# Two feed-forward stages on one core: the first tile's norm, the other tiles' norms, and layer 0's weights and tables move

## The chip, the cores and the metric

The kernel runs on 1 core of a Trainium2 chip. The time is that of one execution on the device, in microseconds (us), the median of 3 runs: 2131.41 us before (2131.36 to 2134.28). The engines are named as in the profile: PE (matrix products), PEld (its weight loads), DVE (vector), ACT (scalar, activation functions), POOL (GpSimd) and SP (which here only issues DMAs). Each engine runs its own list of instructions in order and waits on semaphores.

## The reference

Four blocks run one after the other on x with 4 sequences of 1024 tokens and 128 channels, all fp32: a gated linear attention ("attn_a", which opens and ends with a layer norm), a feed-forward network ("ffn"), a causal softmax attention ("attn_b"), and the same ffn again. x is added to the result of each. The ffn gets `layernorm(x)` and runs two layers; each is:

```
h = shift_token(x)                 # channels 64..127 come from the token before
q, k, v = split(h @ wqkv)          # 8 heads of 64
q, k = l2norm(q) * qs, l2norm(k) * ksc
q, k = rotary_xpos(q, k)           # cos/sin tables times a scale per position
o = local_attention(q, k, v)       # windows of 64, each looks at itself and the one before
x = x + o @ wo
h = layernorm(shift_token(x)) * lg + lb
a, g = split(h @ w1 + b1)
x = x + (a * gelu(g)) @ w2 + b2
```

The scales qs and ksc can be multiplied into the rotary tables, lg into w1 and lb @ w1 into b1, once for all tokens; the kernel does all three.

## The kernel before, in words

x lives in SBUF as `X`, channels on the 128 partitions, 4 x 1024 tokens along a row. A feed-forward stage (`ffn_stage`, called with stage 0 and stage 1) cuts the tokens into 8 tiles t of 128 for each of the 4 sequences b. A step i of its loop (`STEPS`, from -2) works on several of these at once: the q, k, v products of item i+2 (item x is layer x // 32, tile x // 4 % 8, sequence x % 4), the turning of q and k of item i+1, the scores and exponentials of item i, the turning of the probabilities of item i-1, and probabilities times values of item i-2. From step 5 the MLP part of a finished tile is spread over later steps (`mlp_at`). Each engine's order is the order in which the code is written, step by step; nothing reorders it, and a semaphore wait holds all that follows on that engine.

Before the layers, x is normed tile by tile, 512 tokens (128 of each sequence) at once: PE multiplies with `centre` (L367), ACT squares (L632), PE multiplies with `mean` (L376), ACT takes Ln (L638) and Exp (L640), DVE multiplies (L757) into `Y`. The shifted input `H1` of a tile is then made by two DMAs from `Y` (L300, L301), one for the lower 64 channels, one for the upper 64 a token late. The q and k products are L404, v is L413.

The opening of the stage before: SP issues the loads of layer 0's Wqkv, scales, rotary tables and masks (L285 to L288), then `H1` of tiles 0 and 1, then W1, B1, COLS, Wo. Tiles 0, 1 and 2 are normed ahead of the loop. Tiles 3 to 7 are normed in steps 0 to 4 (`norm_at`): centre on PE right behind the q, k products, square on ACT ahead of the exponentials, mean on PE behind the scores, Ln and Exp at the end of ACT's step, and the DVE product at the very start of DVE's next step. POOL clears `KT` and `Voff` (L903, L904), multiplies the scales into layer 0's tables (L909, L913), and after step 2 into layer 1's tables, in both stages. In step -1, PE multiplies W1 with lb (`fold_bias`, L385), and ACT multiplies W1 with lg (`fold_gain`, L645).

In a step DVE works in this order: reciprocal L812 of the sums of the exponentials, rotary products L824 and L827 of item i+2, `QK` times the inverse norms L843 of item i+1, maximum of the scores L849, copy of turned probabilities L872, sum of squares L882, copy of turned keys L894. POOL has the product L927 of item i-1, the sum L933 of the rotary parts and the power L939 (-1/2) of item i+2. ACT has the square L706 and the copy of v L717, 8 exponentials L655, the copy of turned q L738. PE turns probabilities in L458 and q and k in L423; L608 is the product with Wo.

In attn_a, SP's last DMA is issued at 12.8 us, DVE's first convolution (L1379, three instructions with both inputs in SBUF, 3.92 us together) starts at 32.8 us, and POOL's first instruction, a product (L1050), at 52.4 us. In attn_b the heads are done in 16 groups, one every 26 us or so (32 half outputs, L1989, from 980.9 to 1391.4 us); in each SP loads the operands of the group three ahead, 1 MB, and issues small DMAs for the next group.

## Time and profile before

| what | before |
|---|---|
| median of 3 runs | 2131.41 us |
| the profiled execution, its own time | 2133.41 us |
| its span, first to last instruction | 2131.7 us |
| PE busy, share of the span | 93% |
| DVE busy | 84% |
| ACT busy | 64% |
| POOL busy | 58% |
| mean granted PE clock | 0.978 of full |
| attn_a | 0 to 165.4 us |
| ffn, stage 0 | from 165.4 us |
| ffn, stage 1 | from 1403.6 us to the end |

The profile is that of one execution. Busy times overlap between engines. A granted clock of 1.00 is 2.4 GHz, 0.50 is 1.2 GHz.

### The profile page before, as it was taken

The numbers are of one execution on the slowest core, as the hardware profiler recorded it, in microseconds if no ns is written. First come the engines' busy times: TensorE is split into PE (matmuls) and PEld (weight loads), VectorE is DVE, ScalarE is ACT, GpSimd is POOL, SyncE is SP. The second block draws the span as 40 slices with busy tenths as digits, with TensorE's granted clock in tenths as the row PEclk, the third lists the DMA queues.
The fourth block names the chain that finished last, engine by engine and source line by source line (L and its number), as shares of the span: only waits on it lengthen the run. The fifth ranks groups of instructions, "written<-read, shape, count | busy, mean of one in ns | idle before, by whom it ended". The sixth has DMA issues, their size and how long they took to land. (4 is left out here: it accounts for less than half of the span.)

```text
span 2131.7 us, 45589 instructions
## 1 busy us (share of the span) xinstructions
PE 1978.8 (93%) x17020; PEld 1089.2 (51%) x17020; DVE 1786.3 (84%) x2375; ACT 1371.8 (64%) x3443; POOL 1235.2 (58%) x599
## 2 busy tenths in 40 slices
PE   6586899999999999799999999967999999999997
PEld 2233555555555555345544444334555555555554
DVE  6986799999999998458888888547999999999994
ACT  8455567667666666336777767745667666666664
POOL 0216877877777776435122222257887777877771
PEclk9799999999999999999999999989999999999999
DMA  2003211211211111141322222032211111121111
GB/s 65 0 1 103 59 39 36 46 39 34 46 41 36 36 41 26 56 139 64 94 52 52 52 52 52 15 83 64 46 41 33 44 41 36 40 49 44 39 38 31
DMA packets 85489, 101.38 MB, mean 48 GB/s; under 512 B 13520, under 2 KB 60568, under 8 KB 83224
## 3 DMA queue, kind: packets, MB, share of 16 engines
q1 hardware_dynamic: 82840, 96.77, 18.1%
q8 instruction: 138, 2.26, 0.4%
q10 hardware_dynamic: 2432, 1.70, 0.3%
q14 instruction: 79, 0.65, 0.1%
HBM read 33.94 MB, written 10.49 MB: 21 GB/s over the span
## 5 line engine op out<-in xcount | busy, mean ns | idle before, releaser
L939 POOL TENSOR_TENSOR ffn_RN<-ffn_SS,ffn_mhalf 128x16 f32<-128x16 f32 x128 | 372.5, 2910 | 268.5 <-DVE ffn_SS L885 268.1
L933 POOL TENSOR_TENSOR ffn_QK<-ffn_T 128x1024 f32<-128x1024 f32 x128 | 421.5, 3293 | 20.0 <-DVE ffn_T L827 19.8
L655 ACT ACTIVATE ffn_PB<-ffn_s,ffn_NM 128x128 f32<-128x128 f32 x1024 | 361.2, 387 | 102.5 <-DVE ffn_NM L849 102.1
L2087 DVE TENSOR_REDUCE attn_b_NX<-attn_b_s 128x1 f32<-128x512 f32 (+3 forms) x608 | 364.6, 656 | 60.9 <-PE attn_b_s L1788 58.3
L2005 ACT ACTIVATE attn_b_PT<-attn_b_s 128x1024 f32<-128x1024 f32 (+1 forms) x320 | 284.0, 939 | 122.1 <-PE attn_b_s L1822 121.8
L706 ACT ACTIVATE ffn_SQ<-ffn_w 128x1024 f32<-128x1024 f32 x128 | 131.2, 1025 | 307.2 <-DVE ffn_T L827 306.9
L927 POOL TENSOR_TENSOR ffn_PB<-ffn_PB,ffn_RDEN 128x1024 f32<-128x1024 f32 x128 | 243.7, 1904 | 25.3 <-DVE ffn_RDEN L812 25.3
L404 PE MATMUL ffn_w<-ffn_Wqkv,ffn_H 128*128 128x512 f32 x512 | 245.9, 603 | 11.8 <-ACT ffn_SQ L706 4.7
L843 DVE TENSOR_TENSOR ffn_QK<-ffn_QK,ffn_RN 128x1024 f32<-128x1024 f32 x128 | 246.8, 1928 | 1.4 <-POOL ffn_RN L939 0.3
L655 ACT ACTIVATION_READ_ACCUMULATOR ffn_PB<-ffn_s,ffn_NM 128x1 f32 x1024 | 231.5, 226 | 0.0
L1788 PE MATMUL attn_b_s<-attn_b_KS,attn_b_QS 62*128 62x512 f32 (+3 forms) x768 | 223.0, 404 | 0.6 <-DVE attn_b_NX L2087 0.5
L872 DVE COPY ffn_PT<-ffn_w 128x1024 f32<-128x1024 f32 x128 | 156.2, 1220 | 73.0 <-PE ffn_w L458 73.0
L479 PE MATMUL ffn_m<-ffn_HN,ffn_W 128*114 128x512 f32 x360 | 189.3, 608 | 2.0 <-ACT ffn_G L690 2.0
L1822 PE MATMUL attn_b_s<-attn_b_QS,attn_b_KS 64*128 64x512 f32 (+3 forms) x768 | 171.4, 388 | 3.8 <-DMA attn_b_QS<-attn_b_MT 2.2
L824 DVE TENSOR_TENSOR ffn_T<-ffn_w,ffn_rope 128x1024 f32<-128x1024 f32 x128 | 154.3, 1205 | 19.8 <-PE ffn_w L404 19.7
L1841 PE MATMUL attn_b_o<-attn_b_PT,attn_b_VQ 128*32 128x512 f32 (+3 forms) x1536 | 164.9, 502 | 0.2
L827 DVE TENSOR_TENSOR ffn_T<-ffn_w,ffn_rope 128x512 f32<-128x512 f32 x256 | 163.7, 681 | 0.0
L474 PEld LDWEIGHTS ffn_w<-ffn_PT,ffn_Voff 128*64 128x64 f32 x2048 | 106.9, 137 | 106.0 <-issue 98.3
L849 DVE TENSOR_REDUCE ffn_NM<-ffn_s 128x8 f32<-128x1024 f32 x128 | 155.3, 1213 | 3.4 <-PE ffn_s L446 3.1
L404 PEld LDWEIGHTS ffn_w<-ffn_Wqkv,ffn_H 128*128 128x128 f32 x512 | 94.9, 192 | 121.2 <-issue 82.3
L882 DVE TENSOR_REDUCE ffn_SS<-ffn_SQ 128x16 f32<-128x1024 f32 x128 | 154.6, 1208 | 2.2 <-ACT ffn_SQ L706 2.2
L458 PEld LDWEIGHTS ffn_w<-ident,ffn_PB 128*128 128x128 f32 x1024 | 116.3, 142 | 76.2 <-issue 57.9
(257 smaller groups left out, 3772.3 us busy)
## 6 DMA issues: line engine op xcount, KB each, us to landing
ffn_Voff<-ffn_Vcur SPq DMA_DIRECT2D x248, 128.0 KB, 2.3
ffn_H<-ffn_Y SPq DMA_DIRECT2D x64, 128.0 KB, 2.5
ffn_H<-ffn_U SPq DMA_DIRECT2D x64, 128.0 KB, 2.5
attn_b_QS<-attn_b_qk_parts SPq DMA_DIRECT2D x64, 128.0 KB
attn_b_KS<-attn_b_qk_parts SPq DMA_DIRECT2D x64, 128.0 KB
attn_b_qk_parts<-attn_b_RP SPq DMA_DIRECT2D x6, 1024.0 KB, 9.7
ffn_rope<-in_ffn_rope_dram SPq DMA_DIRECT2D x4, 1024.0 KB, 8.1
attn_b_rope<-attn_b_OS SPq DMA_DIRECT2D x252, 16.0 KB
```

Of the source, the lines that this page charges most:

```text
L404: last = pe.matmul(w0_ps[:, c, :], H1[:, g % 2, b, :], Wqkv[:, l, c, :], start=True, stop=True)
L479: pe.matmul(mlp_bank(g, half, j), W1[:, g // NT, half, j, :], HN[:, :], start=True, stop=True)\
L655: last = act.activation(PB[:, x % 2, e, p, :], s_ps[:, e, p * P:(p + 1) * P], ACT.Exp, bias=NM[:, x % 2, e, p:p + 1], accum_out=DEN[:, x % ...
L843: dve.tensor_tensor(qk, qk, RN[:, x % 2, :].unsqueeze(2).broadcast_to([P, 2 * NH, DH]), ALU.mult)\
L927: pool.tensor_tensor(probs_x, probs_x, by, ALU.mult).then_inc(normed, 1)
L933: pool.tensor_tensor(QK[:, x % 2, :, :, :].rearrange("p c q k -> p (c q k)"), T1[:, :, :, :].rearrange("p c h k -> p (c h k)"), T2[:, :, : ...
L939: pool.tensor_tensor(RN[:, x % 2, :], SS[:, x % 2, :], mhalf[:, :], ALU.pow).then_inc(rnorm, 1)
L1788: last = pe.matmul(bank[:, q * width:(q + 1) * width], QS[rows, m % RING, pr, i * P:(i + 1) * P], KS[rows, m % RING, pr, c * 512:c * 512 + ...
L1822: last = pe.matmul(bank[par][:, q * w:(q + 1) * w], KS[rows, n % RING, first + q, j * P:(j + 1) * P], QS[rows, n % RING, first + q, lo:hi] ...
L1841: last = pe.matmul(o_ps[VCOLS * g:VCOLS * (g + 1), lo - half * 512:512], VQ[:, n % 2, g, j, :], PT[:, (n * NPIECE + s) % PRING, g, 0:hi - ...
L2005: act.activation(out, bank, ACT.Exp).then_inc(probs, 1)
L2087: dve.tensor_reduce(at, bank, AX_X, ALU.max, negate=True).then_inc(s1_read, 1)
```

## The change

- **First tile.** It is normed in two halves of 256 columns (`first_centred`, `first_square`, `first_meaned`, `first_rstd`). DVE writes each half straight into the shifted `H1` (`first_input`: lower 64 channels, then the upper 64 a column late, 2 instructions a half), and afterwards into `Y` (`first_out`). The two DMAs of tile 0 are gone, and q, k of items 0 and 1 wait for the first half only.
- **Other tiles.** EARLY is 4: tiles 1 and 2 are normed in step -2, tile 3 in step -1, tiles 4 to 7 in steps 0 to 3. In steps 0 to 3 the centre product stands behind the turned probabilities, the mean product behind the turned q and k, Ln and Exp at the start of ACT's next step, and the DVE product behind the rotary products of DVE's next step.
- **Layer 0's weights and tables.** Wqkv of layer 0, its rotary tables and the scales live in one buffer, `early`, that all stages share. attn_a loads them (SP, behind its own weights), and its POOL multiplies the scales into the tables ahead of its own work. attn_b uses the buffer for `TA` and `TB` and, in groups 3 to 7, loads Wqkv and the finished tables again with 5 DMAs.
- **Folding.** `fold_bias` moves from step -1 to step 4, `fold_gain` to steps 4 and 5, and both are done in stage 0 only; so is the scaling of layer 1's tables. Stage 0 writes W1, B1 and both layers' tables to DRAM in step 6 (6 DMAs) and stage 1 loads them.
- **Clearing.** POOL clears one slice of `KT` and half of `Voff`.

```diff
@@ sync, stage opening
-            sp.dma_start(Wqkv[:, 0, :, :], d["wqkv"][0]...).then_inc(s_qkv, 16)
-            sp.dma_start(QS[:, :, :, :], d["scales"]...).then_inc(s_rope, 16)
-            sp.dma_start(rope[:, 0, :, :, :, :], d["rope"]...).then_inc(s_rope, 16)
+            sp.dma_start(masks[:, :, :, :], d["band"]).then_inc(s_masks, 16)
...
-            shifted_input(0)
-            shifted_input(1)
+            (W1, B1 from saved in stage 1; COLS; Wo)
+            shifted_input(1)
...
+                if i == 6 and stage == 0:
+                    sp.wait_ge(s_w1, DEPTH)
+                    sp.dma_start(saved["w1"], W1[:, :, :, :, :]).then_inc(s_kept, 16)
+                    sp.wait_ge(s_folded, 1)
+                    sp.dma_start(saved["b1"], B1[:, :, :, :]).then_inc(s_kept, 16)
+                    sp.wait_ge(s_scaled, 3)
+                    for l in range(DEPTH):
+                        for w in range(2):
+                            sp.dma_start(saved["rope"][:, l, w], rope[l][:, w, :, :, :]).then_inc(s_kept, 16)
@@ tensor
-            norm_centre(0)
-            norm_centre(1)
-            norm_mean(0)
-            norm_mean(1)
-            norm_centre(2)
-            norm_mean(2)
+            for h in range(2):
+                first_centred(h)
+            for h in range(2):
+                first_meaned(h)
             for i in STEPS:
...
                     project_qk(i + 2)
-                if norm_at(i) is not None:
-                    norm_centre(norm_at(i))
+                if i == -2:
+                    norm_centre(1)
+                    norm_centre(2)
...
                     project_v(i + 2)
+                if i == -2:
+                    norm_mean(1)
+                    norm_mean(2)
+                if i == -1:
+                    norm_centre(3)
+                    norm_mean(3)
...
                     score(i)
-                if i == -1:
-                    fold_bias()
-                if norm_at(i) is not None:
-                    norm_mean(norm_at(i))
...
                     turn_probs(i - 1)
+                if norm_at(i) is not None:
+                    norm_centre(norm_at(i))
...
                     turn(i + 1)
+                if norm_at(i) is not None:
+                    norm_mean(norm_at(i))
+                if i == NT - EARLY and stage == 0:
+                    fold_bias()
@@ scalar
             for i in STEPS:
+                if norm_at(i - 1) is not None:
+                    norm_rstd(norm_at(i - 1))
...
-                if norm_at(i) is not None:
-                    norm_rstd(norm_at(i))
-                if i == -1:
-                    fold_gain()
+                if i == -2:
+                    norm_rstd(1)
+                    norm_rstd(2)
+                if i - (NT - EARLY) in range(DEPTH) and stage == 0:
+                    fold_gain(i - (NT - EARLY))
@@ vector
+            def first_input(h):
+                ...
+                dve.wait_ge(n_rstd, h + 1)
+                dve.tensor_tensor(H1[low, 0, bs, :], centred[low], rs[low], ALU.mult).then_inc(h1_made, 1)
+                dve.tensor_tensor(H1[high, 0, bs, 1:P], centred[high, :, 0:P - 1], rs[high, :, 0:P - 1], ALU.mult)\
+                   .then_inc(h1_made, 1)
...
             for i in STEPS:
-                if norm_at(i - 1) is not None:
-                    norm_out(norm_at(i - 1))
...
                     last.then_inc(roped, 1)
+                if norm_at(i - 1) is not None:
+                    norm_out(norm_at(i - 1))
+                if i == -1:
+                    norm_out(2)
@@ attn_a, sync and gpsimd
+            for b in range(2, NB):
+                sp.wait_ge(s_x[b], 16)
+            sp.dma_start(keep["scales"], ...).then_inc(s_tables, 16)
+            sp.dma_start(keep["rope0"], ...).then_inc(s_tables, 16)
+            sp.dma_start(keep["wqkv0"], ...).then_inc(s_early, 16)
...
+            pool.wait_ge(s_tables, 16 * 2)
+            pool.tensor_tensor(rope0[:, 0, :, :, :], rope0[:, 0, :, :, :], over(by), ALU.mult)
+            for h in range(2):
+                ...
+                pool.tensor_tensor(rope0[:, 1, :, :, a], rope0[:, 1, :, :, a], over(by[:, :, c]), ALU.mult)
@@ attn_b, sync
+                if 3 <= n < 6:
+                    sp.wait_ge(lower, 2 * NB)
+                    sp.dma_start(keep["wqkv0"][:, n - 3, :], ...).then_inc(s_early, 16)
+                if 6 <= n < 8:
+                    sp.dma_start(keep["rope0"][:, n - 6, :, :, :], saved["rope"][:, 0, n - 6]).then_inc(s_early, 16)
```

## Rows read from the trace of the kernel before

**Rows 1.** Stretches: from:to, length, busy of each engine (instructions), granted clock, DMA share, GB/s.

```profile
259.00:300.00 41.00, 39.10 (x387) 23.26 (x386) 37.49 (x46) 27.75 (x89) 32.65 (x13) 1.00 0.18 40
1403.58:1414.60 11.02, 6.14 (x12) 1.95 (x12) 2.17 (x5) 6.91 (x10) 7.15 (x7) 1.00 0.86 244
1414.60:1428.70 14.10, 11.17 (x44) 6.70 (x45) 9.52 (x11) 3.61 (x6) 11.95 (x6) 0.79 0.37 103
```

**Rows 2.** Instructions in order of time, opening of stage 1: start, duration, engine, line, tiles, idle before.

```profile
1404.89 0.60 ACT L632 ACTIVATE ffn_SQ<-ffn_s 128x512 f32<-128x512 f32 x1
...
1405.54 1.12 PE L376 MATMUL ffn_m<-ffn_SQ,mean 128*128 128x512 f32 x2
...
1406.70 0.69 ACT L638 ACTIVATE ffn_RS<-ffn_m,eps 128x512 f32<-128x512 f32 x1 [0.48 <-PE ffn_m L376]
...
1408.08 0.69 DVE L757 TENSOR_TENSOR ffn_Y<-ffn_s,ffn_RS 128x512 f32<-128x512 f32 x1 [4.32 <-ACT ffn_RS L640]
...
1414.61 2.61 PE L404 MATMUL ffn_w<-ffn_Wqkv,ffn_H 128*128 128x512 f32 x4 [2.84 <-DMA ffn_H<-ffn_Y]
```

**Rows 3.** The same view, opening of stage 0.

```profile
165.44 3.75 PE L367 MATMUL ffn_s<-X,centre 128*128 128x512 f32 x4 [4.98 <-PEq L949]
...
176.00 1.98 PE L404 MATMUL ffn_w<-ffn_Wqkv,ffn_H 128*128 128x512 f32 x4 [0.40 <-DMA ffn_H<-ffn_Y]
```

**Rows 4.** The same view, PE alone: where the q, k products of steps start.

```profile
189.49 2.36 PE L404 MATMUL ffn_w<-ffn_Wqkv,ffn_H 128*128 128x512 f32 x4
220.53 1.98 PE L404 MATMUL ffn_w<-ffn_Wqkv,ffn_H 128*128 128x512 f32 x4 [0.44 <-DVE ffn_PT L872]
235.94 3.03 PE L404 MATMUL ffn_w<-ffn_Wqkv,ffn_H 128*128 128x512 f32 x4
258.95 1.88 PE L404 MATMUL ffn_w<-ffn_Wqkv,ffn_H 128*128 128x512 f32 x4
...
1428.73 3.62 PE L404 MATMUL ffn_w<-ffn_Wqkv,ffn_H 128*128 128x512 f32 x4
1450.65 1.96 PE L404 MATMUL ffn_w<-ffn_Wqkv,ffn_H 128*128 128x512 f32 x4 [0.49 <-issue]
1462.35 1.98 PE L404 MATMUL ffn_w<-ffn_Wqkv,ffn_H 128*128 128x512 f32 x4 [0.44 <-DVE ffn_PT L872]
1477.58 1.98 PE L404 MATMUL ffn_w<-ffn_Wqkv,ffn_H 128*128 128x512 f32 x4
1500.24 1.88 PE L404 MATMUL ffn_w<-ffn_Wqkv,ffn_H 128*128 128x512 f32 x4
```

**Rows 5.** The same view, DVE from step 1 into step 2 of stage 1.

```profile
1453.37 0.69 DVE L757 TENSOR_TENSOR ffn_Y<-ffn_m,ffn_RS 128x512 f32<-128x512 f32 x1 [0.89 <-ACT ffn_RS L640]
...
1454.09 1.18 DVE L824 TENSOR_TENSOR ffn_T<-ffn_w,ffn_rope 128x1024 f32<-128x1024 f32 x1
...
1456.37 1.45 DVE L843 TENSOR_TENSOR ffn_QK<-ffn_QK,ffn_RN 128x1024 f32<-128x1024 f32 x1
```

**Rows 6.** The same view, step 3 of stage 1: POOL's table scaling and what it meets.

```profile
1466.59 2.38 POOL L909 TENSOR_TENSOR ffn_rope<-ffn_rope,ffn_QS 128x1024 f32<-128x1024 f32 x1
...
1467.40 2.65 DVE L843 TENSOR_TENSOR ffn_QK<-ffn_QK,ffn_RN 128x1024 f32<-128x1024 f32 x1
...
1468.92 3.47 POOL L913 TENSOR_TENSOR ffn_rope<-ffn_rope,ffn_QS 128x512 f32<-128x512 f32 x2
...
1474.29 1.97 PE L458 MATMUL ffn_w<-ident,ffn_PB 128*128 128x128 f32 x8 [3.10 <-POOL ffn_PB L927]
```

**Rows 7.** Costliest groups of the page: busy, mean ns of one, idle before.

```profile
L706 ACT ACTIVATE ffn_SQ<-ffn_w 128x1024 f32<-128x1024 f32 x128 | 131.2, 1025 | 307.2 <-DVE ffn_T L827 306.9
```

**Rows 8.** Instructions in order of time: the bias fold of stage 0.

```profile
184.31 2.47 PE L385 MATMUL ffn_m<-ffn_COLS,ffn_W 128*114 128x1 f32 x24
```

**Rows 9.** DMA issues by tile: count, KB each, us from issue to landing.

```profile
ffn_rope<-in_ffn_rope_dram SPq DMA_DIRECT2D x4, 1024.0 KB, 8.1
...
attn_b_qk_parts<-attn_b_RP SPq DMA_DIRECT2D x6, 1024.0 KB, 9.7
```

More of the change, by code:

```diff
@@ L403, in project_qk @@
                 for c in range(2):
-                    last = pe.matmul(w0_ps[:, c, :], H1[:, g % 2, b, :], Wqkv[:, l, c, :], start=True, stop=True)
+                    last = pe.matmul(w0_ps[:, c, :], H1[:, g % 2, b, :], Wqkv[l][:, c, :], start=True, stop=True)
                 last.then_inc(qk_mm, 1)
@@ L573, in _ @@
                     pe.wait_ge(hn, g + 1)
-                    if g % NT == 0:
+                    if g % NT == 0 and stage == 0:
                         pe.wait_ge(s_w1, g // NT + 1)
+                    elif g == 0:
+                        pe.wait_ge(s_mlp_w, 16 * 3)
                     if g < LAST:
@@ L895, in _ @@
                                     w1_ps[:, 1, :].rearrange("p (q h c) -> p q h c", q=NPAIR, h=2)).then_inc(kt, 1)
-                if i == -1:
+                if i < 0:
+                    norm_out(3 if i == -1 else 1)
+                if i == NT - EARLY and stage == 0:
                     fold_bias()
@@ L984, in attn_a_stage @@
         s_tap = sem("tap")
+        first = keep["first"]
+        s_early, s_tables = sem("early"), sem("tables")
         xt, xe, n_centred, n_squared, n_var, n_ln, n_rstd, n_out = (
@@ L1044, in _ @@
         def _(pool):
+            pool.wait_ge(s_tables, 16 * 2)
+            rope0, by = keep["rope0"], keep["scales"][:, 0, :, :]
+            over = lambda a: a.unsqueeze(1).broadcast_to([P, NT] + list(a.shape[1:]))
+            pool.tensor_tensor(rope0[:, 0, :, :, :], rope0[:, 0, :, :, :], over(by), ALU.mult)
+            for h in range(2):
+                a, c = slice(32 * h, 32 * h + 32), slice(32 - 32 * h, 64 - 32 * h)
+                pool.tensor_tensor(rope0[:, 1, :, :, a], rope0[:, 1, :, :, a], over(by[:, :, c]), ALU.mult)
             for n in range(NU):
```

226 lines of the change are left out of this document (150 added, 76 removed).

## The prediction

> **What bounds the kernel now.** I read the stretches first: where is PE not full? In the steady part PE is busy 39.10 of 41.00 us, four steps of 10.25 us, at clock 1.00 [rows 1]. In the opening of stage 1 it is busy 6.14 of 11.02 us, and in the two steps that follow 11.17 of 14.10 at clock 0.79. So the steady part is PE's, and the change leaves it as it is; what can be won lies between a stage's start and about step 6, twice. The instructions in order of time then name what PE waits for. Stage 1 starts at 1403.63 us and its first q, k product at 1414.61, released by the DMA into H1 [rows 2]; stage 0 starts at 165.44 and gets there at 176.00 [rows 3]. The starts of the same product, once a step, give the pace [rows 4]: steps 0 to 3 take 31.0 us in stage 0 and 33.6 in stage 1, step 3 alone 15.4 and 15.2, steps 4 and 5 together 23.0 and 22.7. All of it is on the path, as each step's product waits for the step before.
>
> **The first tile.** Before, 10.56 and 11.0 us pass to the first product. After, the chain starts with ACT's square at 1.3 us: the 512-column centre product was read 1.26 us after its start [rows 2], at once behind ACT's table load (1.28 us in both stages), so half a product doesn't let it begin earlier. A half instruction I price from two sizes: ACT takes 0.60 at 512 columns [rows 2] and 1.03 at 1024 [rows 7], so 0.21 less at 256: square 0.39, Ln 0.48, Exp 0.46 (Ln and Exp together fill the 1.38 between 1406.70 and 1408.08). The mean takes 1.16 from its start to Ln at 512 columns; half of its two passes of about 0.43 falls away, so 0.73. DVE takes 0.69 at 512 and 1.18 at 1024, so 0.44 at 256, two of them. With 0.05 for each hand-over: 1.3 + 0.39 + 0.05 + 0.73 + 0.48 + 0.46 + 0.88 + 0.1 = 4.4 us. Stage 1 gains 11.0 - 4.4 = 6.6. Stage 0 opens at half the clock (two centre products take 3.75 us, [rows 3]), so the half centres end 1.8 us after the start and the mean takes 1.15: about 4.9, with products at half speed behind it; gain 5.6. Together **12.2**. That Wqkv and tables lie in SBUF already is what lets this chain count: before, the tables landed 8.1 us after issue [rows 9], and would be late next. Clearing less on POOL is worth nothing, as POOL had no work before the first rotary parts. In steps -2 and -1 PE now has the centres and means of tiles 1 to 3 (3 x 1.7 us), in gaps in which it waited for ACT and DVE; I traced both steps with the rows' durations and get 13.7 us where the rows give 13.5 and 14.1 (176.00 to 189.49, 1414.61 to 1428.73). Counted **0**, bounds -3 (PE at half clock, where they no longer fit) and +1.
>
> **Steps 0 to 2.** Before, DVE's step starts with the norm product, which waits for Exp (0.89 idle, [rows 5]), which stands behind Ln, the copy of q and all exponentials. So the rotary product starts at 1454.09, 3.44 us after the q, k product of 1450.65 that feeds it, where 2.0 would do. After, it waits only for that product and for the reciprocal. The new loop, from one q, k product to the next: product 2.0, rotary parts 2.3 (1454.09 to 1456.37), square 1.03, turned probabilities 1.0 (1.97 at half clock, [rows 6]), centre 0.9, turning of q and k 1.0, mean 0.9, hand-overs 0.3: 9.4 us. The hand trace of DVE, ACT and POOL beside it gives 9.5: ACT's square of the norm now waits for a centre that comes late and holds the exponentials by about 0.6 us, which still fits. Step 0 has no probabilities to turn and takes 8.2. Steps 0 to 2 are thus 8.2 + 9.5 + 9.7 = 27.4 against 31.0 and 33.6: **3.6** and **6.2**. Bounds: 0 (the held exponentials give all of it back) and, as POOL is busy 32.65 us in four steady steps [rows 1], thus 8.2 in each, at most 1.2 us a step more.
>
> **Step 3.** POOL's scaling of layer 1's tables is 2.38 + 3.47 = 5.85 us, and the probabilities behind it make PE wait 3.10 us [rows 6]. Stage 0 keeps it: 15.4 stays, **0**. Stage 1 drops it: 15.2 becomes 9.6, **5.6** (bounds 3.1 and 6.7).
>
> **Steps 4 and 5.** The norm of tile 7 leaves step 4; in stage 0 the bias fold, 2.47 us of PE [rows 8], comes in where PE turns q and k, and two ACT products of 0.8 us. Before, the fold lay in a wait of step -1. By hand 20.5 us in stage 1, 21.5 in stage 0 (the fold half hidden behind POOL, still late from step 3): **2.2** and **1.5** of 22.7 and 23.0. Bounds 0 and 3.5 each.
>
> **DVE against POOL.** L843 took 1.45 us beside a POOL sum that began later, and 2.65 when it began inside L909 [rows 5, 6]. With shorter steps it meets POOL more often. I take 0.4 us for each of 4 steps: **-1.6**, bounds -5 and 0. The Trainium skill, page "SBUF — State Buffer", section "Who interferes with whom", says that a DVE instruction with two SBUF inputs is blocked for the whole of a POOL instruction that reads SBUF and began first, and that one with a single SBUF input is not. Row and rule agree here: L909 ends at 1468.97, and 1.2 us behind that is 1470.2, where L843 ended at 1470.05. By the rule the norm product (one input in PSUM) is free to move and L843 alone pays; the sum would be the same.
>
> **The moved loads.** In attn_a SP issues 3 DMAs behind its last one of before (12.8 us), and nothing is queued behind them. At 8.1 us for the tables they land near 23 us and POOL scales to about 29, by 5.85 us of work [rows 6]; its own first work was at 52 us. In attn_b SP issues 5 DMAs of 256 or 512 KB behind the load of a group; at 8.1 us for 1 MB both are through after 12 us of a group's 26, before the small DMAs that the next group waits for. Stage 0's 6 DMAs to DRAM in step 6 are 2.7 MB, at 9.7 us per MB 26 us [rows 9]; the next transfer that a step waits for is H2 in step 10, some 38 us on. All **0**; together the lower bound is -6 (below) and the upper 0.
>
> Sum: 12.2 + 3.6 + 6.2 + 5.6 + 2.2 + 1.5 - 1.6 = 29.7, say 30 us. Against the profiled execution's 2133.4 that is 2103.4; that execution lies 2.0 above the median, so the median forecast is **2101.4 us**.
>
> **Rivals.**
> - *Spreading gives nothing back.* In each of steps 0 to 3 the square of the norm stands ahead of the exponentials on ACT and waits for a centre product behind the turned probabilities, which wait for POOL. For it: 0.6 us a step are lost already in my trace, and POOL's 8.2 us a step leave it 1.3. Against it: the loop closes over PE, not over ACT. Then only 12.2 + 5.6 - 1.6 = 16.2: 2115.2.
> - *The scaling in attn_a meets the convolution.* attn_a's three L1379 start at 32.8 us and have both inputs in SBUF, like L843. If the tables land after 27 us, up to 5.85 us of them are held on DVE's path: 2107. Against it: the 8.1 us.
> - *Slower: the copies to DRAM hold SP's queue.* H2 of step 10, in order behind 26 us of stores, is late from a transfer of 38 us on; the kernel is slower than before only from 38 + 30 = 68 us, that is 2.7 MB at under 40 GB/s, where the rows give 105. If they took 75 us: 2138.
> - *The opening doesn't do what it says,* because q and k of item 0 wait for something else (masks, W1, a clock at half through steps -2 to 0). Half clock costs about 1 to 3 us a stage: 2105, and with the first tile's gain gone altogether 2113.
>
> **How the numbers follow.** Chances: the forecast with its bounds 0.66, spreading gives nothing 0.14, attn_a's collision 0.08, the opening 0.08, no difference 0.02, slower 0.02. The forecast's own range is 2094 (each of some 12 steps 0.6 us quicker) to 2109; with the first rival it reaches to 2115. I give 2093 to 2115. This kernel's runs tell 0.2% (4.3 us) from no change. All cases but the last two are faster by more than that: faster 0.96, same 0.02, slower 0.02.
>
> **What would show it.** The first L404 product 4.4 us after the start of stage 1 and about 5 after that of stage 0; its pace 9.5 in steps 1 and 2 and 15 in step 3 of stage 0, 9.6 in step 3 of stage 1; the steady four steps at 41.0; attn_a still 165.4 us long and attn_b as long as before. Wrong: ACT's norm square with an idle time of over 1 us ahead of the exponentials in steps 1 to 3; L1379 over 1.4 us each; PE's centre or turned probabilities waiting for DVE; an H2 transfer late in step 10.

## The result and the profile after

The changed kernel takes **2114.19 us** (median of 4 runs, 2112.15 to 2119.32) against 2131.93 of the kernel before on the same chip: ratio **0.9911**, 95% interval 0.9891 to 0.9931, so about 19 us faster. The forecast was 30 us, or 2101.4 us; the time lies inside the range given (2093 to 2115) but outside the likeliest case's own (2094 to 2109). The profiled execution took 2112.15 us, span 2110.4 us.

All starts below are counted from the first memset of a feed-forward stage (165.55 and 1400.04 us, before 165.40 and 1403.59); a step runs from its q, k product to that of the next step; "item 8" is the q, k product that opens step 6, up to which the opening was forecast.

| us | stage 0 before | after | stage 1 before | after |
|---|---|---|---|---|
| start to first product | 10.60 | 4.88 | 11.02 | 4.88 |
| steps -2, -1 | 13.49 | 16.47 | 14.12 | 17.04 |
| steps 0, 1, 2 | 31.04 | 27.57 | 33.62 | 26.14 |
| step 3 | 15.41 | 17.75 | 15.23 | 9.38 |
| steps 4, 5 | 23.01 | 25.40 | 22.66 | 20.92 |
| start to item 8 | 93.55 | 92.07 | 96.65 | 78.36 |

Stage 1 gives 18.3 us, stage 0 only 1.5: 19.8 together, which is the whole result to within what the rest of the program varies by from one execution to the next. The stretches of the changed kernel (from:to, length, busy of PE, its weight loads, DVE, ACT and POOL with their instructions, granted clock, DMA share, GB/s), which answer to [rows 1]:

```profile
170.40:186.90 16.50, 13.30 (x33) 5.98 (x33) 13.04 (x16) 8.67 (x14) 7.63 (x3) 0.90 0.23 56
214.50:257.60 43.10, 34.88 (x307) 22.94 (x306) 29.61 (x36) 22.92 (x78) 29.59 (x13) 0.84 0.12 27
257.60:298.60 41.00, 39.28 (x387) 23.42 (x386) 37.62 (x46) 27.54 (x88) 32.01 (x13) 1.00 0.36 108
...
1400.50:1404.90 4.40, 3.35 (x8) 1.76 (x7) 0.85 (x3) 3.31 (x7) 2.34 (x2) 0.50 0.76 225
1404.90:1422.00 17.10, 13.90 (x33) 6.16 (x34) 13.05 (x16) 8.60 (x14) 7.64 (x3) 0.87 0.22 53
1422.00:1478.40 56.40, 50.60 (x495) 29.57 (x494) 53.36 (x66) 38.35 (x131) 47.27 (x18) 1.00 0.27 73
```

The four steady steps are 41.00 us as before, at clock 1.00. From step 0 of stage 1 on the clock is 1.00 too. Two stretches are bad: the steps -2 and -1 (0.90 and 0.87), and steps 3 to 5 of stage 0 (0.84, PE busy 34.88 of 43.10 us). Those are the two places where the forecast failed. A third is small: step 0 of stage 0 has its q, k product at half clock and takes 9.22 us, where that of stage 1 takes 7.80:

```profile
186.90 3.32 PE L445 MATMUL ffn_w<-early,ffn_H 128*128 128x512 f32 x4
```

**The opening, step -2 and step -1.** Instructions of the changed kernel in order of time, stage 0 and then two of stage 1; they answer to [rows 2, 3]. L395 is the half centre product, L836 writes the normed half straight into the shifted input, L445 is the q, k product, L696 the norm's square, L847 the norm product, L1030 POOL's rotary sum, L941 the scaling of q and k:

```profile
165.59 2.05 PE L395 MATMUL ffn_s<-X,centre 128*128 128x256 f32 x4 [4.99 <-PEq L1046]
...
169.50 0.42 DVE L836 TENSOR_TENSOR ffn_H<-ffn_s,ffn_RS 64x256 f32<-64x256 f32 x1 [3.68 <-ACT ffn_RS L690]
...
170.43 3.52 PE L445 MATMUL ffn_w<-early,ffn_H 128*128 128x512 f32 x4 [1.06 <-DVE ffn_H L837]
...
182.33 0.68 DVE L847 TENSOR_TENSOR ffn_Y<-ffn_s,ffn_RS 128x512 f32<-128x512 f32 x1
...
182.49 2.35 POOL L1030 TENSOR_TENSOR ffn_QK<-ffn_T 128x1024 f32<-128x1024 f32 x1 [0.54 <-DVE ffn_T L921]
182.93 2.99 DVE L941 TENSOR_TENSOR ffn_QK<-ffn_QK,ffn_RN 128x1024 f32<-128x1024 f32 x1
...
1404.92 3.78 PE L445 MATMUL ffn_w<-early,ffn_H 128*128 128x512 f32 x4 [1.06 <-DVE ffn_H L837]
```

The first product starts 4.88 us after the memset. Two things are to be seen behind it. It takes 3.52 and 3.78 us where 1.88 is its time at full clock: it runs at half. And L941 takes 2.99 us where its own work is 1.22, since POOL's sum began 0.44 us before it; the norm product at 182.33, put ahead of it, made it come second.

**Steps 3 and 4 of stage 0.** First the kernel before, from its centre product of step 3 on: L367 centre, L376 mean, L458 turned probabilities, L423 turning of q and k.

```profile
223.56 1.12 PE L367 MATMUL ffn_m<-X,centre 128*128 128x512 f32 x2 [1.05 <-DVE ffn_Y L757]
...
228.48 1.13 PE L376 MATMUL ffn_m<-ffn_SQ,mean 128*128 128x512 f32 x2 [0.64 <-ACT ffn_SQ L632]
...
232.47 1.97 PE L458 MATMUL ffn_w<-ident,ffn_PB 128*128 128x128 f32 x8 [2.86 <-POOL ffn_PB L927]
234.23 1.91 PE L423 MATMUL ffn_w<-ident,ffn_QK 128*128 128x128 f32 x8
```

Then the changed one: L1013 is the end of POOL's scaling, L500 the turned probabilities, L408 centre, L464 turning, L417 mean, L847 the norm product, L426 the bias fold.

```profile
220.62 3.44 POOL L1013 TENSOR_TENSOR ffn_rope<-ffn_rope,early 128x512 f32<-128x512 f32 x2
...
224.02 1.89 POOL L1024 TENSOR_TENSOR ffn_PB<-ffn_PB,ffn_RDEN 128x1024 f32<-128x1024 f32 x1
...
225.97 1.97 PE L500 MATMUL ffn_w<-ident,ffn_PB 128*128 128x128 f32 x8 [5.77 <-POOL ffn_PB L1024]
227.73 1.92 PE L408 MATMUL ffn_m<-X,centre 128*128 128x512 f32 x2
...
229.44 1.92 PE L464 MATMUL ffn_w<-ident,ffn_QK 128*128 128x128 f32 x8
229.68 0.60 ACT L696 ACTIVATE ffn_H<-ffn_m 128x512 f32<-128x512 f32 x1 [8.85 <-PE ffn_m L408]
...
231.15 1.24 PE L417 MATMUL ffn_m<-ffn_H,mean 128*128 128x512 f32 x2
...
232.22 1.88 PE L445 MATMUL ffn_w<-early,ffn_H 128*128 128x512 f32 x4
...
236.48 0.68 DVE L847 TENSOR_TENSOR ffn_Y<-ffn_m,ffn_HN 128x512 f32<-128x512 f32 x1
236.64 2.36 POOL L1030 TENSOR_TENSOR ffn_QK<-ffn_T 128x1024 f32<-128x1024 f32 x1 [1.25 <-DVE ffn_T L921]
...
237.07 3.01 DVE L941 TENSOR_TENSOR ffn_QK<-ffn_QK,ffn_RN 128x1024 f32<-128x1024 f32 x1
...
240.14 1.09 PE L464 MATMUL ffn_w<-ident,ffn_QK 128*128 128x128 f32 x8 [1.35 <-DVE ffn_QK L941]
241.07 3.95 PE L426 MATMUL ffn_m<-ffn_COLS,ffn_W 128*114 128x1 f32 x24
...
244.88 3.76 PE L445 MATMUL ffn_w<-early,ffn_H 128*128 128x512 f32 x4
```

From the step's q, k product to the turned probabilities it is 11.94 us before (220.53 to 232.47, [rows 4]) and 11.50 after (214.47 to 225.97). From there to the next q, k product it is 3.47 before and 6.25 after. Before, two products stood behind the wait; after, four, as the centre and the mean were moved there, and all but the end of the last run at half clock. PE's wait grew from 2.86 to 5.77 us by the same move: the centre and mean no longer fill it. In step 4 the same thing happens to L941 as in step -1: the norm product stands ahead of it (236.48), POOL's sum begins 0.43 us before it, and it takes 3.01 us. PE's turning of q and k waits 1.35 us for it, and behind that wait the bias fold takes 3.95 us instead of 2.47 [rows 8] and the next q, k product 3.76 instead of 1.88.

### The profile page after: what moved, and what is told of

Its sections match the earlier page's. It is cut to its first block and busy times, and to the rows that moved or that the text cites. A ratio compares the mean times of both kernels' runs of the same rounds, so it can differ in the third digit from the quotient of the medians.

```text
span 2110.4 us, 45555 instructions
## 1 busy us (share of the span) xinstructions
PE 1973.5 (94%) x17004; PEld 1089.5 (52%) x17004; DVE 1791.7 (85%) x2386; ACT 1370.4 (65%) x3447; POOL 1215.8 (58%) x587
## 5 line engine op out<-in xcount | busy, mean ns | idle before, releaser
L1030 POOL TENSOR_TENSOR ffn_QK<-ffn_T 128x1024 f32<-128x1024 f32 x128 | 419.5, 3277 | 37.3 <-DVE ffn_T L921 37.3
L941 DVE TENSOR_TENSOR ffn_QK<-ffn_QK,ffn_RN 128x1024 f32<-128x1024 f32 x128 | 251.0, 1961 | 1.6 <-POOL ffn_RN L1036 0.6
L500 PEld LDWEIGHTS ffn_w<-ident,ffn_PB 128*128 128x128 f32 x1024 | 115.9, 142 | 74.4 <-issue 56.2
L2327 POOL TENSOR_SCALAR_AFFINE_SELECT attn_b_PT<-attn_b_PT 128x512 f32<-128x512 f32 x104 | 67.2, 647 | 140.7 <-ACT attn_b_PT L2128 140.7
L500 PE MATMUL ffn_w<-ident,ffn_PB 128*128 128x128 f32 x1024 | 137.3, 278 | 10.7 <-POOL ffn_PB L1024 6.9
L464 PE MATMUL ffn_w<-ident,ffn_QK 128*128 128x128 f32 x1024 | 136.9, 277 | 8.1 <-DVE ffn_QK L941 6.3
L516 PE MATMUL ffn_w<-ffn_PT,ffn_Voff 128*64 128x64 f32 x2048 | 132.6, 228 | 8.7 <-DVE ffn_KT L992 6.4
```

The lines of the kernel that those rows point to most:

```text
L464: last = pe.transpose(w1_ps[:, c, p * P:(p + 1) * P], QK[:, x % 2, c, p, :], ident[:, :])
L500: last = pe.transpose(w0_ps[:, e, p * P:(p + 1) * P], PB[:, x % 2, e, p, :], ident[:, :])
L516: last = pe.matmul(w1_ps[e * DH:(e + 1) * DH, 1, p * P + w * WIN:p * P + (w + 1) * WIN], values, PT[:, e, p, w * WIN:(w + 1) * WIN], start ...
L941: dve.tensor_tensor(qk, qk, RN[:, x % 2, :].unsqueeze(2).broadcast_to([P, 2 * NH, DH]), ALU.mult)\
L1030: pool.tensor_tensor(QK[:, x % 2, :, :, :].rearrange("p c q k -> p (c q k)"), T1[:, :, :, :].rearrange("p c h k -> p (c h k)"), T2[:, :, : ...
```

## The experiments

Eleven variants of the changed kernel ran, and the changed kernel itself once more (after_again), in three batches of four beside the kernel before. "Openings" is start to item 8, stage 0 plus stage 1, of the profiled execution (before 190.2).

| kernel | stage 0 | stage 1 | openings | median, us | ratio to before (95%) |
|---|---|---|---|---|---|
| the changed kernel | 92.07 | 78.36 | 170.4 | 2114.19 | 0.9911 (0.9891 to 0.9931) |
| a_no_scale | 80.56 | 79.22 | 159.8 | 2103.66 | 0.9855 (0.984 to 0.987) |
| b_centre_first | 90.63 | 81.11 | 171.7 | 2117.99 | 0.9916 (0.9899 to 0.9934) |
| c_no_fold | 89.24 | 76.25 | 165.5 | 2112.56 | 0.9892 (0.9877 to 0.9907) |
| d_scale_twice | 92.07 | 89.26 | 181.3 | 2123.53 | 0.9944 (0.9928 to 0.9961) |
| e_out_behind | 84.81 | 78.58 | 163.4 | 2107.36 | 0.9868 (0.9847 to 0.9889) |
| f_warm | 87.18 | 77.03 | 164.2 | 2110.03 | 0.9882 (0.9858 to 0.9907) |
| g_first_by_dma | 95.67 | 81.97 | 177.6 | 2123.33 | 0.9943 (0.9924 to 0.9962) |
| s_spread_scale | 80.51 | 78.09 | 158.6 | 2106.32 | 0.9864 (0.9843 to 0.9885) |
| w_busy_in_stall | 84.70 | 79.22 | 163.9 | 2113.15 | 0.9886 (0.9856 to 0.9916) |
| e1_one_out_behind | 88.79 | 76.20 | 165.0 | 2110.51 | 0.9870 (0.9844 to 0.9895) |
| h_all_three | 76.74 | 76.18 | 152.9 | 2095.48 | 0.9800 (0.9777 to 0.9823) |
| after_again | 92.09 | 78.34 | 170.4 | 2118.61 | 0.9911 (0.9884 to 0.9937) |

The openings alone give each median to within 4 us (before's median of the batch less 190.2 plus the openings: for h_all_three 2135.7 - 190.2 + 152.9 = 2098.4 against 2095.5).

One caution on the openings: the code of stage 1 is that of the changed kernel in six of these traces (the changed kernel twice, a, c, s and w), and its opening took from 76.25 to 79.22 us. All of that lies in steps -2 (6.11 to 8.21) and 0 (7.79 to 9.21), where the q, k product runs at full clock in one execution and at half in another, and 0.2 us in the start; steps 1 to 5 agree to 0.02 us. A difference of up to 3 us in an opening is a finding only if it lies in other steps.

**a_no_scale: POOL's scaling taken out.**

```diff
-                if i == 2 and stage == 0:
-                    pool.wait_ge(s_rope1, 16)
-                    scale_rope1()
```

> The changed kernel with POOL's scaling of layer 1's tables left out in stage 0 (3 POOL instructions, 5.8 us; the tables of layer 1 stay unscaled). Theory: step 3 of stage 0 (17.75 us) is long because the centre product of tile 7 stands behind the turned probabilities, which wait for POOL, and ACT's square and all exponentials wait behind it; then without the scaling step 3 takes 9.4 as in stage 1, the kernel is 8 to 9 us quicker than the changed one, step 4 still about 12 (the fold). Rival: step 3 is long from a half clock of PE or from a DMA; then it stays over 12 us without the scaling.

Step 3 of stage 0 took 9.38 us instead of 17.75, step 4 10.27 instead of 12.66 (12 was expected), step 5 11.98 instead of 12.74: 5.8 us of POOL's work (2.36 + 3.44) cost 11.5 us of the opening. All three late steps of stage 0 thus hang on the scaling, the fold's too.

**b_centre_first: the centre product back ahead of the turned probabilities.**

```diff
+                if norm_at(i) is not None:
+                    norm_centre(norm_at(i))
                 if real(i - 1):
                     turn_probs(i - 1)
-                if norm_at(i) is not None:
-                    norm_centre(norm_at(i))
```

> The changed kernel with the centre product of tiles 4 to 7 ahead of the turned probabilities instead of behind them; nothing else. Theory (late norm square holds the exponentials while POOL scales): step 3 of stage 0 falls from 17.75 to about 15.4, as before the change, as the exponentials run beside the scaling; the other steps stay within 0.3 us of 9.1 to 9.4; kernel 2 to 3 us quicker than the changed one. Rival (POOL's loop alone sets step 3): it stays at 17.5 or more. If the centre product now waits for the norm product of the tile before, steps 1 and 2 become longer by up to 1 us each.

This one was to settle whether ACT is to blame, whose square L696 waits 8.85 us and holds the exponentials. In order of time, PE and ACT of b_centre_first in step 3 of stage 0:

```profile
221.30 0.60 ACT L696 ACTIVATE ffn_H<-ffn_m 128x512 f32<-128x512 f32 x1 [0.33 <-PE ffn_m L408]
...
226.40 1.97 PE L500 MATMUL ffn_w<-ident,ffn_PB 128*128 128x128 f32 x8 [5.14 <-POOL ffn_PB L1024]
228.16 1.91 PE L464 MATMUL ffn_w<-ident,ffn_QK 128*128 128x128 f32 x8
...
229.87 1.92 PE L417 MATMUL ffn_m<-ffn_H,mean 128*128 128x512 f32 x2
```

ACT's wait is 0.33 us now and the exponentials begin at 223.34 instead of 230.18, and yet the step takes 17.09 us: 0.66 less, and not the 15.4 expected. Behind the probabilities there is one product less, and 5.18 us instead of 6.25 to the next q, k product. The held exponentials are not the cause. PE still comes out of a wait of 5.14 us at half clock. Stage 1 got 2.75 us longer, 2.55 of it in steps -1 and 0, in which PE's order is the same as in the changed kernel.

**c_no_fold: the folds of bias and gain left out.** On all three engines the calls of fold_bias and fold_gain, and the waits for them, are gone:

```diff
-                if i == NT - EARLY and stage == 0:
-                    fold_bias()
```

> The changed kernel without fold_bias and fold_gain in stage 0 (24 PE products of one column, 2 ACT instructions, 1 DVE instruction; W1 and B1 are used as loaded). Theory: the fold lies on PE's path in step 4 and PE's clock falls to 1.2 GHz behind it, so step 4 falls from 12.66 to 9.3 and step 5 from 12.74 to 11.6: 4 to 5 us quicker than the changed kernel. Rival (the fold is half hidden, as the prediction had it): at most 1.5 us in the two steps together, and the half clock stays in step 5.

Step 3 stays at 17.80; step 4 takes 10.17 instead of 12.66 and step 5 12.36 instead of 12.74. So leaving the fold out gives 2.9 us, not the 4 to 5 expected; the scaling of q and k still takes 3.00 us in step 4. Without the scaling (a_no_scale) the fold is there and steps 4 and 5 take 22.25 us, 1.3 more than stage 1's 20.92: the fold costs 1.3 us by itself and 2.9 behind the stall. What makes it dear there is shown by e_out_behind below. (The 2.1 us that stage 1 is shorter in this trace have nothing to do with the fold: they are step -2 at full clock.)

**d_scale_twice: layer 1's tables scaled in stage 1 as well.**

```diff
-                if i == 2 and stage == 0:
-                    pool.wait_ge(s_rope1, 16)
+                if i == 2:
+                    pool.wait_ge(s_rope1, 32 if stage else 16)
                     scale_rope1()
```

> The changed kernel with POOL's scaling of layer 1's tables done in stage 1 too, after step 2 (the scales are multiplied in a second time). Theory: step 3 of stage 1 goes from 9.38 to about 17.7 as in stage 0, 8 us slower than the changed kernel: the dropped scaling is then worth more in the new order than the 5.9 us that it gained against the old one. Rival: 15.2 as before the change, 5.8 us slower.

Step 3 of stage 1 took 17.79 us, as in stage 0, and the same row appears (PE of d_scale_twice, stage 1):

```profile
1463.83 1.97 PE L500 MATMUL ffn_w<-ident,ffn_PB 128*128 128x128 f32 x8 [5.75 <-POOL ffn_PB L1021]
```

Stage 1 has no fold; its steps 4 and 5 took 10.19 and 12.36 us, as in stage 0 of c_no_fold (10.17 and 12.36). The scaling alone costs 8.4 us in step 3 and 1.6 in the two behind it, and it does so in either stage.

**w_busy_in_stall: PE kept busy in the stall.**

```diff
+                if i == NT - EARLY - 1 and stage == 0:
+                    pe.wait_ge(n_out, normed_to(NT - 2))
+                    for _ in range(6):
+                        pe.matmul(centre_bank(NT - 1), keep["centre"][:, :], xt[:, :, (NT - 1) * P:NT * P],
+                                  start=True, stop=True)
                 if real(i - 1):
                     turn_probs(i - 1)
```

> The changed kernel with six more centre products of tile 7 (the same product, written over and over into the bank that it fills anyway) ahead of the turned probabilities of step 3 in stage 0, where PE otherwise waits 5.77 us for POOL's probabilities. Step 3 of stage 0 took 17.75 us. Theory (PE comes out of the wait at half clock, and the centre, the turning and the mean that the changed order puts behind the wait all pay it): with PE busy in the wait they run at full clock, step 3 takes 15 to 16 us, step 4 (12.66) loses up to 1.5, and the q, k product of step 6 comes 3 to 4 us earlier than at 92.0. Rival (the order of ACT and DVE behind POOL sets the end, and PE's clock only follows): 17.75 stays within 0.3, or grows by what the added products last beyond the wait. Stage 1 unchanged.

This is the run that settles step 3. Instructions in order of time, the same stretch as above (L626 is the added work; DVE's scaling of q and k is L946 here and POOL's sum L1035):

```profile
222.65 5.42 PE L626 MATMUL ffn_m<-X,centre 128*128 128x512 f32 x12
...
228.51 1.09 PE L500 MATMUL ffn_w<-ident,ffn_PB 128*128 128x128 f32 x8 [0.45 <-POOL ffn_PB L1029]
229.44 1.02 PE L408 MATMUL ffn_m<-X,centre 128*128 128x512 f32 x2
...
230.30 1.04 PE L464 MATMUL ffn_w<-ident,ffn_QK 128*128 128x128 f32 x8
...
231.17 1.10 PE L417 MATMUL ffn_m<-ffn_H,mean 128*128 128x512 f32 x2
...
236.97 1.22 DVE L946 TENSOR_TENSOR ffn_QK<-ffn_QK,ffn_RN 128x1024 f32<-128x1024 f32 x1
237.01 3.38 POOL L1035 TENSOR_TENSOR ffn_QK<-ffn_T 128x1024 f32<-128x1024 f32 x1
...
239.49 2.47 PE L426 MATMUL ffn_m<-ffn_COLS,ffn_W 128*114 128x1 f32 x24
...
241.82 1.96 PE L445 MATMUL ffn_w<-early,ffn_H 128*128 128x512 f32 x4
```

The four products behind the wait take 3.60 us (228.51 to 232.11) instead of 6.25, with nothing else changed; the granted clock from 214.8 to 252.8 is 1.00. Step 3 falls to 15.13 us, step 4 from 12.66 to 9.71, step 5 from 12.74 to 10.94, item 8 from 92.1 to 84.7 us. That is 7.4 us for work that computes nothing, more than the 3 to 4 expected. The surplus is in steps 4 and 5: with the four products done sooner, DVE's L946 begins 0.04 us before POOL's sum in step 4 instead of 0.43 behind it and takes 1.22 us instead of 3.01, and the fold is back at 2.47 us. The whole program shows 5.3 us of it (ratio 0.9886 against 0.9911, intervals overlapping); stage 1 was 0.9 us longer in this trace.

**e_out_behind and e1_one_out_behind: the norm product behind the scaling of q and k.** The diff is that of e1_one_out_behind, in step -1 alone; e_out_behind moves the norm products of tiles 4 to 7 in the same way:

```diff
-                if i == -1:
-                    norm_out(2)
...
                        .then_inc(scaled, 1)
+                if i == -1:
+                    norm_out(2)
```

> The changed kernel with DVE's norm product of tiles 2 and 4 to 7 moved from ahead of L941 (the product of q, k with the inverse norms, two SBUF inputs) to right behind it. Theory: in step -1 L941 takes 3.0 us instead of 1.2 because the norm product ahead of it lets POOL's sum (L1030) start first; moved, L941 starts with the sum, takes 1.2, and step -1 falls from 8.83 to about 7.1 in both stages: 3.5 us for the kernel, a little more from steps 0 to 4. Rival: step -1 is set by ACT's and PE's added norm work of tile 3, then it stays at 8.8 though L941 is short; or the norm product is late for the centre product, and steps 0 to 3 grow by 0.5 us each.

> The changed kernel with only the norm product of tile 2, in step -1, moved behind DVE's scaling of q and k (L941); the products of tiles 4 to 6 keep their place. Theory (in step -1 the norm product lets POOL's sum begin first, and L941 then takes 3.0 us; in steps 1 to 3 the later product made the centre late): step -1 takes 6.9 instead of 8.83 in both stages and steps 1 to 3 stay at 9.07, 9.28 and (stage 1) 9.38; the time falls by 3.8 us or 0.18% against the changed kernel. Rival (the time won in step -1 is given back by the next steps, whatever stands in them): the q, k product of step 6 comes within 1 us of 92.0 and 78.4.

DVE (its L937 is the scaling) and POOL of e_out_behind, in step -1 and then in step 4 of stage 0:

```profile
185.16 1.22 DVE L937 TENSOR_TENSOR ffn_QK<-ffn_QK,ffn_RN 128x1024 f32<-128x1024 f32 x1
185.32 3.28 POOL L1030 TENSOR_TENSOR ffn_QK<-ffn_T 128x1024 f32<-128x1024 f32 x1 [0.55 <-DVE ffn_T L921]
...
236.64 1.21 DVE L937 TENSOR_TENSOR ffn_QK<-ffn_QK,ffn_RN 128x1024 f32<-128x1024 f32 x1
236.80 3.29 POOL L1030 TENSOR_TENSOR ffn_QK<-ffn_T 128x1024 f32<-128x1024 f32 x1 [0.69 <-DVE ffn_T L921]
```

Now DVE begins first by 0.16 us: its instruction takes 1.22 us instead of 2.99 and POOL's 3.28 instead of 2.35. Step -1 falls from 8.83 to 6.93 us in both stages. In e_out_behind steps 1 to 4 grow by 0.45, 0.86, 0.75 and 0.34 us in stage 1, as the norm product comes late: PE's centre product waits 0.17, 0.59 and 0.59 us for it in steps 1 to 3. e1_one_out_behind keeps the gain and has no such loss: 9.07, 9.28, 9.38. Item 8 comes 3.3 and 2.2 us earlier than in the changed kernel; 1.9 of each is step -1, and 1.4 in stage 0 is step 0, whose q, k product ran at full clock. Its rival (given back later) falls.

e_out_behind shows one thing more. In stage 0 its steps 3 to 5 take 17.11, 9.70 and 10.94 us instead of 17.75, 12.66 and 12.74. The scaling, the stall (PE waits 5.66 us) and the fold are all there, but with the norm product behind it the scaling of q and k begins 0.16 us before POOL's sum in step 4, takes 1.21 us, and PE turns q and k without a wait, with the fold at 2.47. So the norm product ahead of L941 costs some 3 us in step 4 of stage 0, more than in step -1, as the fold stands behind it. The fold without this swap (9.70 us) is 0.4 us over stage 1's step 4 (9.28), the swap without the fold (c_no_fold, 10.17) is 0.9 over it, and both together (12.66) are 3.4.

**f_warm: PE kept busy up to a stage's start.** Five products at the end of attn_a, and eight at the end of attn_b:

```diff
+            pe.wait_ge(lnq, 2 * NU)
+            for _ in range(5):
+                pe.matmul(ss_ps[:, 0, :], keep["mean"][:, :], OUT[:, (NB - 1) % 2, CT - 1, half(1)], start=True, stop=True)
```

> The changed kernel with products that nobody reads on PE in the waits at the ends of attn_a (5 of 512 columns behind the last one) and attn_b (7 ahead of the last output products, 1 behind). Theory: the openings run at 1.2 GHz because PE stood idle for 5 to 7 us before the stage; kept busy, the granted clock of the first 8 us rises from 0.50 towards 1.00, the first product comes 0.5 to 0.8 us sooner (4.2 instead of 4.9) and step -2 falls from 7.6 or 8.2 to 6.1: 2 to 3 us a stage, 4 to 6 us for the kernel. Rival: the barrier between the stages is enough to drop the clock; then nothing changes.

The first product comes at 4.36 us in both stages instead of 4.88, as the half centres run at full clock (1.10 us instead of 2.05), and step -2 of stage 1 takes 6.11 us instead of 8.21. But step -2 of stage 0 takes 7.81 (7.64 in the changed kernel), and step 0 of stage 1 takes 9.11 instead of 7.80, as now its q, k product is the one at half clock. The openings are 6.2 us shorter in all, in the region of the 4 to 6 expected, but not for the expected reason: 3.1 us lie in the first products and step -2 of stage 1, 1.3 are given back in its step 0, and 4.4 came behind step -2 in stage 0, in its steps 0 and 3 to 5. The q, k product of stage 1's item 0 in f_warm, and then in h_all_three, which has the same added products:

```profile
1402.77 1.98 PE L445 MATMUL ffn_w<-early,ffn_H 128*128 128x512 f32 x4 [1.49 <-DVE ffn_H L837]
```

```profile
1391.68 3.78 PE L447 MATMUL ffn_w<-early,ffn_H 128*128 128x512 f32 x4 [1.07 <-DVE ffn_H L839]
```

Full clock in one, half in the other, so the added products do not decide it; in c_no_fold, without them, step -2 of stage 1 took 6.11 us as well. That the half clock costs 1.5 to 2.1 us of this step is shown (7.64 and 8.21 against 6.11); what would give it back reliably stays open.

**g_first_by_dma: the first tile's halves normed into Y and brought to the shifted input by DMA,** with the parts loaded early left as they are, and with SP issuing the transfers of tiles 0 and 1 ahead of W1 and what follows it:

```diff
-                if g == 0 and b % 2 == 0:
-                    pe.wait_ge(h1_made, b + 2)
-                elif b == 0:
+                if b == 0:
                     pe.wait_ge(s_h1[g % 2], h1_loads(g))
```

> The changed kernel with the first tile's shifted input made by the two DMAs from Y again (tile 0 still normed in halves; q, k of item 0 wait for the DMAs; DVE's four direct products into the input left away). Theory: the DMA path costs 2.5 us from issue to landing, a semaphore and the second half's norm: the first q, k product comes 4 to 4.5 us later in each stage (about 9 instead of 4.9), 8 to 9 us for the kernel. Rival: the gain of the first tile came from the loads that are no longer in the way, and the direct write is worth under 2 us a stage.

The first product comes at 8.50 and 8.52 us, 3.6 later in each stage. SP issues the two transfers at 1417.37 and 1418.13 and PE goes on at 1420.64:

```profile
1418.13 0.65 SPq L318 DMA_DIRECT2D ffn_H<-ffn_Y  x1
1420.64 2.07 PE L446 MATMUL ffn_w<-early,ffn_H 128*128 128x512 f32 x2 [4.71 <-DMA ffn_H<-ffn_Y]
```

So of the 11.9 us that the first tile gives, 7.3 come from writing the shifted input directly, and 4.6 from the halves and what was loaded ahead.

**s_spread_scale: layer 1's tables scaled in 24 parts over steps 8 to 22,** nothing left out:

```diff
+                    if stage == 0 and 8 <= i < 24 and i % 2 == 0:
+                        scale_tile((i - 8) // 2)
```

> The changed kernel with POOL's scaling of layer 1's tables in stage 0 cut into 8 tiles of 3 short instructions, one tile in each of steps 8, 10, ... 22, between POOL's sum and its power, where POOL waits 1.8 us in the steady part; the copy of those tables to DRAM moves from step 6 to 28. Theory: step 3 of stage 0 is 9.4 as without scaling, the two stages' openings are then alike but for the fold, the steady steps stay at 41.0 us in four: 8 to 11 us quicker than the changed kernel. Rival: the pieces (1.0 us) hold DVE's L941 or the probabilities in their steps, 0.5 to 1 us each, and half of it is given back.

Item 8 of stage 0 comes at 80.51 us, as with no scaling at all (80.56), 11.6 us earlier than in the changed kernel. In the steps that now hold the parts it costs nothing: from the q, k product of item 8 to that of item 26 it is 183.14 us, and 183.18 in the changed kernel. So the rival (half of it given back) falls.

**h_all_three and after_again: the repairs together, and the changed kernel beside them.** h_all_three is s_spread_scale, e1_one_out_behind and f_warm in one.

> Three repairs of the changed kernel together: layer 1's tables scaled in 24 parts over steps 8 to 22 instead of at once in step 2, the norm product of step -1 behind L941, and products that keep PE busy across a stage's start. Nothing is left out of the computation. If they add up: first product at 4.4 us in both stages, step -1 at 6.9, step 3 of stage 0 at 9.4, the q, k product of step 6 at about 78 us in stage 0 and 74.5 in stage 1; the ratio to the kernel before is 0.983, or 0.992 to the changed kernel. Rival (the warm products and the earlier L941 win the same time): 0.985.

> The changed kernel as it is, beside the others on the same chip, as their reference: ratio to the kernel before 0.991, the q, k product of step 6 at 92.0 and 78.4 us.

h_all_three takes **2095.48 us** (2092.64 to 2097.9, 5 runs) against 2118.61 of the changed kernel on the same chip and 2135.69 of before: ratio 0.9800, interval 0.9777 to 0.9823, 1.1% below the changed kernel. Its stretches, the openings of both stages and four steady steps:

```profile
165.90:170.30 4.40, 2.25 (x9) 1.38 (x9) 1.04 (x6) 3.61 (x7) 2.79 (x3) 0.97 0.72 196
1386.80:1391.60 4.80, 3.15 (x8) 1.81 (x8) 0.97 (x5) 3.65 (x7) 2.79 (x3) 0.69 0.69 189
242.70:283.70 41.00, 39.28 (x387) 23.40 (x386) 37.67 (x46) 27.82 (x89) 33.24 (x16) 1.00 0.29 83
```

The openings add up as expected (152.9 us against 152.5), but not each: stage 0 is 1.3 us earlier (76.7 against 78), stage 1 1.7 us later (76.2 against 74.5), as its step -2 ran at half clock (7.97 us). The ratio is lower than the 0.983 expected: the openings alone would give 2098.4 us, and the other 3 us do not lie in them and are not explained. Both stages' openings now agree to 0.6 us; the steady steps, with the scaling's parts in POOL, are still 41.00.

**What single executions hide.** attn_b took 514.2 us in the first profile of the changed kernel (885.88 to 1400.04) and 520.8 in after_again (888.41 to 1409.25), which is the same code; before it took 517.5. The stretch at its start, of the first and then of after_again:

```profile
886.00:950.00 64.00, 57.08 (x208) 27.04 (x208) 37.24 (x55) 28.10 (x41) 39.87 (x14) 0.97 0.53 157
```

```profile
886.00:950.00 64.00, 56.27 (x172) 26.60 (x172) 32.55 (x48) 24.41 (x36) 40.02 (x15) 0.85 0.52 156
```

The clock there is 0.97 in one and 0.85 in the other. A difference of some microseconds between two medians of a few runs says little. The openings, step by step, say more: to 0.1 us in steps 1 to 5, and in steps -2 and 0 only together with the clock at which their q, k product ran.

## Why the prediction was right or wrong

The direction was right and the time fell inside the range, but a third of the forecast gain is missing, and that it still fell inside is in part luck. The forecast's own range ended at 2109 us; it was stretched to 2115 for the rival "spreading gives nothing back", whose mechanism did not set the time, and 2114.19 lies in the stretched part (after_again, the same kernel measured again, gave 2118.61 beside 2135.69, the same ratio). Two steps of the prediction failed: that steps -2 and -1 stay as long as they were, and that steps 3 to 5 of stage 0 stay or gain. By its own terms, predicted and measured gain in us (from the step table in the section on the result):

| term | predicted | measured |
|---|---|---|
| first tile, both stages | 12.2 | 11.9 |
| steps -2 and -1, both | 0 (bounds -3 and +1) | -5.9 |
| steps 0 to 2, stage 0 and 1 | 3.6 + 6.2, less 1.6 | 3.5 + 7.5 |
| step 3, stage 1 | 5.6 | 5.9 |
| step 3, stage 0 | 0 | -2.3 |
| steps 4 and 5, stage 1 | 2.2 | 1.7 |
| steps 4 and 5, stage 0 | 1.5 | -2.4 |
| sum | 29.7 | 19.8 |

- **First tile: right,** 4.88 us in both against 4.9 and 4.4. In stage 1 the forecast had the half centres and means at full clock; they ran at half (0.50 in the stretch from 1400.50), 0.5 us, which is what f_warm wins there (4.36).
- **Steps -2 and -1: wrong, -5.9 us, beyond the bound of -3.** It said "I traced both steps ... and get 13.7"; they took 16.5 and 17.0. The hand trace charged L941 its 1.2 us, while the norm product put ahead of it made POOL begin first: 1.9 us a stage (e1_one_out_behind). The collision was priced only in the term of the four steps behind. The other part is the first product at half clock, named as the bound and not taken, though the forecast itself counted the half clock into stage 0's first tile: 1.5 us in stage 0 and 2.1 in stage 1 (7.64 and 8.21 against 6.11). Without either, by the runs that are free of one of them (c_no_fold, e1_one_out_behind), the two steps would take 6.11 + 6.93 = 13.0 us, so the rest of the hand trace was 0.7 us too long.
- **Steps 0 to 2: right in stage 1, and in stage 0 by errors that cancel.** Stage 1 takes 7.80, 9.07 and 9.27 us against 8.2, 9.5 and 9.7, each 0.4 us less. Stage 0 takes 9.22, 9.07 and 9.28: its step 0 is 1.0 us over the forecast, at half clock (3.32 us for the q, k product), and the other two are under it. No collision charge was due here: the three L941 together take 4.15 and 4.14 us, where L843 took 4.86 and 3.89 before.
- **Step 3, stage 1: right,** 9.38 against 9.6, and d_scale_twice puts the 8.4 us back.
- **Step 3, stage 0: wrong, 2.3 us.** "15.4 stays" holds only if nothing but the wait's position counts. Its own change list had moved the centre and the mean behind the turned probabilities: two more products behind a longer wait, at half clock. At full clock the 15.4 would have been right (15.13 in w_busy_in_stall).
- **Steps 4 and 5, stage 0: wrong, 3.9 us.** "The fold half hidden" holds as soon as L941 is not held: w_busy_in_stall takes 20.65 us for both steps and e_out_behind 20.64, under the 21.5 forecast. In the changed kernel POOL's sum came first, L941 took 3.01 us, PE waited for it, and behind that wait the fold took 3.95 and the product behind it 3.76. It is the same missing step as in step -1: what the norm product ahead of L941 does to it.
- **The moved loads: right, 0, as far as it can be told.** attn_a lasts as long as before (stage 0 starts at 165.55 and 165.40). POOL scales layer 0's tables from 22.45 to 27.3 us, ahead of the convolution, which takes 3.92 or 3.93 us in every trace, so the rival of a collision there fell. In the other traces stage 0 starts at 165.9 to 168.4; in s_spread_scale, the latest, the clock from 143 to 155 us is 0.77 where it is 0.86 in the changed kernel's first trace and before, long after the moved loads. attn_b's 514.2 and 520.8 us for the same code lie on both sides of the 517.5 before, so an effect under 3 us in it is not excluded. The six stores to DRAM are issued from 264.69 to 269.6 us and the H2 load of step 10 at 299.24, and the steady steps stay at 41.0: the slower rival fell.
- **The rival "spreading gives nothing back" names 2115.2, within 1 us of the measured time, and is wrong all the same:** steps 0 to 2 gave 11.0 us. Its mechanism is in the trace (L696 waiting 8.85 us in step 3 of stage 0) and costs at most the 0.7 us of b_centre_first in that step.
- **The rival on the opening** gave the clock 1 to 3 us a stage (2105). The mechanism was there and as large as that (2.9 us in steps -2 and 0 of stage 0, 2.1 in step -2 of stage 1), with the collision beside it.

The Trainium skill, page "SBUF — State Buffer", section "Who interferes with whom", adds that the order of issue, not the shape, decides who is blocked. The runs agree: 0.16 and 0.04 us ahead of POOL, L941 takes 1.22 us; 0.44 behind it 2.99. The forecast had used the rule for the blocked side only, and called the norm product "free to move"; it is not held itself (0.68 us), but it moves L941 to the other side of the lock.

The Trainium skill, page "TensorE: Matmul & The Clock Gate", section "HAM oscillation — how this bites in real kernels", says that a wait which recurs between short bursts of products makes each burst start at the low clock, and advises to order the loop so that PE stays busy. The rows agree for the one wait that was filled: behind 5.77 us the four products took 6.25 us, and with the wait filled 3.60.
